# A recommendation tower: seven quads of rows in every period, and layer 3 in the other dot bank

**Trace summary.** The page is one execution under the profiler, slowest core; times in us unless marked ns, Lnnn a source line. Parts: engine busy times, 40 slices in busy tenths (PEclk is TensorE's granted clock), DMA queues, the critical chain, the costliest instruction groups (busy, mean ns, idle before and its releaser), DMA issues.

```text
span 567.2 us, 19509 instructions
## 1 busy us (share of the span) xinstructions
PE 516.1 (91%) x7304; PEld 493.7 (87%) x7304; DVE 375.0 (66%) x804; ACT 271.6 (48%) x405; POOL 403.0 (71%) x419
## 2 busy tenths in 40 slices
PE   0567998999999999999999999999999999899797
PEld 0456897999899998999989998999989999799786
DVE  1375976677666866757766776767767577566753
ACT  0444554544554363645544445544635355454652
POOL 6787877777777777767777677767777777767710
PEclk9998999999999999999999999999999999999999
DMA  8999343444434444434444444334444444344310
GB/s 174 267 240 283 88 130 110 116 123 125 124 108 121 135 117 121 119 105 125 126 114 115 117 113 128 112 107 125 117 122 115 115 125 124 103 109 109 112 31 1
DMA packets 37956, 70.49 MB, mean 124 GB/s; under 512 B 13815, under 2 KB 21134, under 8 KB 37862
## 3 DMA queue, kind: packets, MB, share of 16 engines
q0 software_dynamic: 19824, 54.16, 34.1%
q1 hardware_dynamic: 12250, 9.83, 7.4%
q10 hardware_dynamic: 5788, 5.25, 4.0%
HBM read 69.20 MB, written 0.01 MB: 122 GB/s over the span
## 4 chain that ended last, share of the span: by engine, by line
PE 86%; POOL 4%; issue 3%; ACT 2%; DMA 2%; DVE 1%; DVEq 0%
PE sel_ps L448 30%; PE gram_ps L388 21%; PE tr_ps L357 16%; PE gram_ps L410 9%; POOL rows L343 4%; PE gram_ps L420 4%; DMA rows<-in_tbl,ids_sb 2%; PE gram_ps L428 1%; PE gram_ps L399 1%; ACT emb_t L568 1%; PE sel_ps L388 1%; PE tr_ps L410 1%; PE tr_ps L388 1%; DVE emb_t L568 0%; ACT dots L583 0%
## 5 line engine op out<-in xcount | busy, mean ns | idle before, releaser
L343 POOL DMA_INDIRECT rows<-in_tbl,ids_sb x413 | 402.3, 974 | 137.6 <-issue 124.1
L448 PE MATMUL sel_ps<-onehot,sel_high 125*128 125x256 f32 x736 | 186.9, 293 | 5.0 <-issue 2.4
L448 PE MATMUL sel_ps<-onehot,sel_low 125*128 125x256 f32 x736 | 180.1, 283 | 0.0
L568 ACT COPY emb_t<-tr_ps 128x512 f32<-128x512 f32 (+1 forms) x112 | 121.5, 1089 | 100.7 <-PE tr_ps L357 93.0
L448 PEld LDWEIGHTS sel_ps<-onehot,sel_high 125*128 125x128 f32 x736 | 141.1, 192 | 11.0 <-issue 8.4
L568 DVE COPY emb_t<-tr_ps 128x512 f32<-128x512 f32 (+1 forms) x112 | 118.9, 1063 | 36.6 <-PE tr_ps L357 35.6
L448 PEld LDWEIGHTS sel_ps<-onehot,sel_low 125*128 125x128 f32 x736 | 141.6, 192 | 0.0
L357 PE MATMUL tr_ps<-ident,rows 128*128 128x128 f32 x826 | 114.9, 281 | 27.3 <-DMA rows<-in_tbl,ids_sb 27.3
L388 PEld LDWEIGHTS gram_ps<-emb_t 128*64 128x64 f32 x3840 | 115.7, 138 | 15.0 <-issue 13.6
L388 PE MATMUL gram_ps<-emb_t 128*64 128x62 f32 x3840 | 120.8, 223 | 7.8 <-ACT emb_t L568 4.3
L662 DVE TENSOR_SCALAR onehot<-sel_ids,row_numbers 125x256 fp32r<-125x256 int32 x336 | 100.5, 367 | 35.3 <-PE sel_ps L448 34.0
(11 more groups left out here) (50 smaller groups left out, 172.5 us busy)
## 6 DMA issues: line engine op xcount, KB each, us to landing
fetched<-in_tbl SPq DMA_DIRECT2D x896, 1.0 KB
rows<-in_tbl,ids_sb POOLq DMA_INDIRECT x413
sel_raw<-in_tbl SPq DMA_DIRECT2D x6, 896.0 KB
sel_ids<-in_ids_by_field ACTq DMA_DIRECT2D x40, 128.0 KB
w_sb<-in_W_top SPq DMA_DIRECT2D x1, 1024.0 KB, 23.3
sel_raw<-in_tbl SPq DMA_DIRECT2D x6, 104.0 KB
dots_t<-in_ids_by_field SPq DMA_DIRECT2D x4, 128.0 KB, 12.8
w_sb<-in_W_top SPq DMA_DIRECT2D x1, 512.0 KB, 24.1
```

Of the source, the lines that this page charges most:

```text
L343: pool.indirect_dma_start(out=rows[:, slot, :], out_offset=None, in_=tables[f], in_offset=bass.IndirectOffsetOnAxis(ap=ids_sb[:, t, f:f + ...
L448: last = nc.tensor.matmul(sel_ps[j % 2][:, h, :], table[:, i, c, h * P:(h + 1) * P], onehot[:, c, :], start=(c == 0 and table is sel_high) ...
L568: copy(emb_t[t % PAIR][:, h, :, first:first + count].rearrange("p (g s) f -> p f s g", s=QUAD), tr_ps[h][g % 2][:, 0:count, :].rearrange(" ...
```

**Timings so far.**

| | before |
|---|---|
| time, median of three | 569.84 us |
| time of the profiled execution | 568.89 us |
| its span | 567.2 us |
| TensorE busy | 516.1 us (91%) |
| VectorE busy | 375.0 us (66%) |
| ScalarE busy | 271.6 us (48%) |
| GpSimd busy | 403.0 us (71%) |
| GpSimd gathers (line 343) | 413 of 974 ns, 137.6 us idle ahead of them, 124.1 us of it issue |
| VectorE copy of a block of dots (line 583) | 599 ns |
| ScalarE copy of a selected column (line 576) | 649 ns |
| TensorE on the chain that ended last | 86% |
| granted TensorE clock, mean | 0.994 |

**Reference program.**

```python
e = jnp.stack([tbl_f[ids[:, f]] for f in range(32)], axis=1)   # 2048 x 32 x 256
dots = jnp.einsum('bnd,bmd->bnm', e, e)
z = dots[:, iu, ju]                                            # 496 pairs i < j
h = jnp.concatenate([z, dense_ctx], axis=1)                    # 2048 x 512
h = jnp.maximum(h @ W_top1 + b_top1, 0.0)                      # 512 x 512
h = jnp.maximum(h @ W_top2 + b_top2, 0.0)                      # 512 x 256
y = h @ W_top3                                                 # 256 x 1
```

**Change tried.**

`quad_turned` now counts one quad ahead in every period behind period 1, not only in the odd ones. So period 1 turns eight quads, and all later ones seven: the first quad of each next tile is turned as the last one of the period. In the odd period layer 3 stands behind both halves of quad 5 and ahead of quad 6. Layer 3 writes the second half of bank 1 instead of bank 0; the first fill of bank 0 waits for the copy of layer 2's first half, and the first fill of bank 1 for the copy of y. On VectorE, the even period copies the first early selected column of the odd tile ahead of the last block of a fill's dots instead of behind it.

```diff
     def quad_turned(t, at):
-        g = t * quads + at + (t % PAIR if t > 1 else 0)
+        g = t * quads + at + (t > 1)
         return g if g < len(every_quad) else None
...
+        def y_ps(t):
+            return mlp_ps(t, 1)[0:1, P:2 * P]
...
# gram(t, fill), TensorE
                 elif k == 0:
+                    wait(pe, hid2_copied[0], t)
+                else:
                     wait(pe, y_copied, t)
-                else:
-                    wait(pe, hid2_copied[1], t)
...
# layer3(t), TensorE
-                    last = nc.tensor.matmul(mlp_ps(t, 0)[0:1, 0:P], w3_sb[:, i:i + 1], hid2_of(t)[:, i, :],
+                    last = nc.tensor.matmul(y_ps(t), w3_sb[:, i:i + 1], hid2_of(t)[:, i, :],
...
# odd_period(t), TensorE
                 layer2(t - 1)
-                transpose(quad_turned(t, 5), 0)
+                turning(5)
                 layer3(t - 1)
-                transpose(quad_turned(t, 5), 1)
+                turning(6)
                 if t == 1:
-                    turning(6)
+                    turning(7)
...
# even_period(t), TensorE
                 turning(6)
                 select(late[3], 1)
-                turning(7)
...
# y_copy(t), VectorE
-                copy(y_of(t), mlp_ps(t, 0)[0:1, 0:P]).then_inc(y_copied, 1)
+                copy(y_of(t), y_ps(t)).then_inc(y_copied, 1)
...
# odd_period(t), VectorE
                 emb(5)
                 y_copy(t - 1)
+                emb(6)
                 if t == 1:
-                    emb(6)
+                    emb(7)
...
# even_period(t), VectorE
                 emb(0)
-                dots_copy(dve, 0, copy, t - 1, 1)
-                for job in jobs(t - 1):
+                dve.wait_ge(gram_done[0], t * fills_each)
+                for s in range(QUAD - 1):
+                    dots_block(copy, t - 1, 2, s)
+                for job in jobs(t - 1)[:1]:
                     dve.wait_ge(gram_done[1], t * fills_each)
+                    sel_copy(copy, job, 1)
+                dots_block(copy, t - 1, 2, QUAD - 1).then_inc(dots_copied[0], 1)
+                for job in jobs(t - 1)[1:]:
                     sel_copy(copy, job, 1)
                 emb(1)
...
                 build_onehot(after[3], 1)
-                emb(7)
...
# odd_period(t), ScalarE
                 emb(5)
+                emb(6)
                 if t == 1:
-                    emb(6)
+                    emb(7)
                 store_y(t - 1)
...
# even_period(t), ScalarE
                 copy_selected(t, late[3])
-                emb(7)
                 store_y(t - 1)
```

**Forecast.** TensorE, hardly waiting between 60 and 520 us, does the same matmuls, so only waits move the time; 0.2 + 0.3 + 0.35 = 0.85 us a pair, 6 us in all, gives 564.0 us, range 559.5 to 569.5 us.

**Effect.** Change in run time: +0.48%.

The changed kernel took 570.65 us, the median of 20 runs (566.48 to 575.28 us), against 568.17 us for the kernel before in its 20 runs (564.44 to 570.48 us). The ratio is 1.0048, with a 95% interval of 1.0029 to 1.0066: about half a per cent slower.

What follows compares the result with a forecast made beforehand.

Steps and rivals of the forecast that it cites:

- the sum: Over the whole kernel: 0.2 + 0.3 + 0.35 = 0.85 us saved a pair of periods, 6 us in all.
- the gain at the end of the even periods: End of an even period: without the quad, the Gram matmuls start near 258.55 instead of 258.85, 0.3 us earlier.
- the 0.35 us ahead of the one-hot matmuls: Ahead of the one-hot matmuls: the 0.35 us wait should go, as VectorE frees the bank 0.6 us sooner.
- The gain at the odd end: End of an odd period: layer 3 and the extra quad fill waits; it stays or comes 0.2 us earlier.
- The gather as the way to a slower kernel: Odd periods, seven quads: if 13 buffered rows run dry, TensorE waits up to a microsecond each time; 576 us.

**Why the prediction was wrong.**

It forecast 564.0 us, 0.7 to 1.0% below the kernel before, and the change made the kernel 0.48% slower. The main cause: turning each next tile's first quad one period early costs more than the rest of the change saves. Layer 3's new place and bank and VectorE's new order alone, with the quads left as they were, gave a ratio of 0.9860; the whole change gave 1.0048. The moved quad costs the difference, 1.9%, in two parts.

The first part, 0.85% or some 5 us, is that of the first four periods: with the quads left as they were there, and the rest of the change in place, the ratio was 0.9963. GpSimd has no row to spare there, and TensorE waits for the gather; only about 1 us of this part (0.78 us in period 3 and 0.19 us in period 4 of the traces) is the cost that the later periods have too.

The second part, 1.0% or some 6 us, is that of the later periods. The traces of these two runs give 4.0 us of it to the five odd periods from 5 to 13 (the quad takes 0.78 us of the end of most of them, 28.45 against 27.67 us). The even period that the quad left did not get shorter: the five from 6 to 14 took 2.5 us more in all than with the quad left there, 187.2 against 184.7 us. Each of these ratios is known to 0.2 to 0.4%.

The steps of the sum that failed are the gain at the end of the even periods, the 0.35 us ahead of the one-hot matmuls, and the gather in the first periods, which the sum put at nothing. Two periods in a row were to become 0.85 us shorter; outside of those that had been long before, they went from 65.8 to 65.75 us, and the first two periods of the trace lost 4.89 us.

**The gain at the odd end, forecast as 0.2 us with the quad in it: right as a sum.** The odd periods went from 28.60 to 28.45 us. The forecast set the quad's 1.04 us against the 0.7 us of a wait that the quad would fill and most of 0.3 us at layer 3. What was not seen is that layer 3's new place takes nearly all of both waits away by itself: it is worth 0.93 us (28.60 to 27.67 us with the quads left as they were), and the quad then spends 0.78 us of it. The quad had hardly any wait left to fill (0.17 us).

**The gain at the end of the even periods, forecast as 0.3 us from taking the quad away: this step failed.** There ScalarE makes two copies of selected columns, one for each tile of a pair, and the Gram matmuls of the next period wait for the first. The prediction took the start of the second copy as the end of the first, and let the Gram matmuls start 0.15 us later. In both traces they start about 0.45 us behind the start of the second copy and 0.85 us behind that of the first (0.86 before, 0.85 after), so before the change too it was the copy that set their start, and the quad beside it was free. The gain was 0.03 us. With a quad put back beside the copy, taken from between the halves of the selection ahead of it, the even periods fell by 0.8 us, from at least 37.30 to about 36.5 us, and the kernel to a ratio of 0.9939.

**The gain of 0.35 us ahead of the one-hot matmuls: the wait was removed, and the time given back.** In period 8 the even period's first selection (32 one-hot matmuls) started 9.64 us into the period instead of 10.22, 0.58 us sooner. The last half of its last selection started at 34.26 us instead of 34.14: the 0.58 us had gone. These are the idle times of TensorE's weight loads from 60 to 520 us ahead of the one-hot matmuls, first before and then after:

```profile
PEld sel_ps L448 <- issue: 5.7, 15, 0.6
PEld sel_ps L448 <- DVE onehot L662: 0.5, 3, 0.2
```

```profile
PEld sel_ps L450 <- issue: 3.5, 14, 0.5
PEld sel_ps L450 <- DVE onehot L663: 1.9, 11, 0.2
```

The waits for VectorE's one-hot matrices rose from 0.5 to 1.9 us, as a new matrix can only be built when the matmuls have read the old one. The order of the quads took another part: the short quad and the full one around the last selection's first half took 0.60 and 0.79 us until the next one-hot matmul, where the full one and the short one had taken 0.80 and 0.35 us, 0.24 us less in all. That the order is not all of it is shown by the kernel with the quads left as they were: its last half started at 34.09 us in period 8, with hardly anything of the 0.58 us left, and at 33.63 us in period 6, with most of it kept. What decides between the two stays open.

**The gather as the way to a slower kernel: the right mechanism in the wrong place.** The prediction named it, gave a kernel slower by over 1% a chance of 7%, and thought of 13 buffered rows that would run dry in every odd period. From 170 us to 520 us the buffers did not run dry: GpSimd itself waited for free ones, 14.6 us in all after the change. But from 60 to 170 us it hardly waited for a free buffer, first before and then after (total us, times, longest us):

```profile
POOL rows L343 <- PE tr_ps L357: 1.2, 4, 0.3
```

```profile
POOL rows L345 <- PE tr_ps L359: 0.3, 1, 0.3
```

It issued a row every 1.25 us in that time, so the rows came as early as they could: the last row of the quad that the change moved into period 1 was issued at 86.72 us before and at 87.18 us after. The start of the kernel was the one stretch where a row could not be had earlier, and the sum had no term for it. With the new division in periods 1 and 2 as the only change, the kernel was 0.57% slower (0.30 to 0.84%), with 4.2 us of waits for rows there.

With periods 1 and 2 alone put back to seven and eight quads, the waits for rows stood in periods 3 and 4 and the ratio was 1.0037; with the idle time at the end of period 1 filled with other matmuls it was 1.0048. That is how a supplier's rate shows: the wait goes wherever the demand stands first.

**What to carry to other kernels.**

Moving work out of a place is a gain only if the place gets shorter: look for what else runs beside it, and if the next step starts at a fixed distance behind another engine's copy, the work was free there. When a step is done one turn earlier, ask of each supplier in each stretch whether it could have delivered earlier; an engine that hardly ever waits for a free buffer could not, whatever its busy share over the whole kernel says (here 71%). And split a change before judging it: here one part was worth 1.4% and the other took 1.9%.

**What the runs showed of the hardware.**

The granted clock of TensorE did not answer to the same idle time in the same way. Ahead of the last turning of dots TensorE stood still for 3.40 us in the trace before and 3.37 us in the trace after. Before, the clock stayed at 1.00 (length, busy time by engine, clock, DMA share, GB/s):

```profile
536.00:538.00 2.00, 0.00 (x0) 0.00 (x0) 1.78 (x6) 1.52 (x3) 1.39 (x3) 1.00 0.33 102
538.00:540.00 2.00, 1.86 (x17) 1.90 (x18) 1.22 (x3) 0.70 (x2) 1.70 (x2) 1.00 0.41 125
```

After, it was at half speed from 540 to 546 us:

```profile
538.00:540.00 2.00, 0.00 (x0) 0.01 (x1) 1.79 (x6) 1.45 (x3) 0.80 (x1) 0.79 0.41 121
540.00:542.00 2.00, 1.98 (x10) 2.00 (x11) 0.42 (x1) 0.37 (x1) 0.00 (x0) 0.50 0.03 10
```

This made period 15 2.82 us longer. The same idle time of 3.37 to 3.40 us stands in all eight traces of this case: in three of them the clock stayed at 1.00 behind it and period 15 took 22.06 to 22.09 us, in the other five the clock fell and it took 23.68 to 24.91 us. Behind the idle time at the end of period 1 it fell in the changed kernel (2.91 us, half speed from 88.6 us on) and did not where the new division of quads was the only change (2.5 us). In the runs of the changed kernel the mean clock went from 0.979 to 0.994, and the time from 575 us down to between 566.5 and 570.0 us; so it is likely that part of the spread from run to run is whether the clock falls in such gaps.

Two copies of ScalarE in a row overlap in the profile: the second started 0.40 us behind the first, which is given as 0.60 us long, and TensorE, which waited for the first, started 0.85 us behind its start.
